# Edge weights, segment scans and the rescaling factor placed in PSUM in the edge stage of a graph transformer

**Profiler page.** One profiled execution on the slowest core, in us unless ns is written; L12 is line 12 of the kernel. 1 busy time (PEld: TensorE's weight loads), 2 busy tenths in 40 slices (PEclk: granted clock), 3 DMA queues, 4 the chain that ended last, 5 costly groups with the idle time before them and its releaser, 6 DMA issues. The chain is left out here.

```text
span 7181.0 us, 97031 instructions
## 1 busy us (share of the span) xinstructions
PE 6204.1 (86%) x25396; PEld 4188.4 (58%) x25396; DVE 4778.0 (67%) x9039; ACT 3499.2 (49%) x7980; POOL 3013.3 (42%) x3027
## 2 busy tenths in 40 slices
PE   0888998989978899988997889999989756999999
PEld 0855555556676555555666655655556423666666
DVE  4588998965556899987454688999845584232223
ACT  0567777742245777775223577777622211222223
POOL 1177777730015777775001477777700131000000
PEclk9999999989988999998998999999999997999999
DMA  5777777730057777774003877777600201000000
GB/s 147 257 241 216 219 218 217 220 93 32 29 194 253 215 220 222 220 216 144 29 29 122 277 212 217 221 220 222 199 24 32 70 26 24 23 23 23 23 23 18
DMA packets 603202, 1010.75 MB, mean 141 GB/s; under 512 B 113687, under 2 KB 436723, under 8 KB 602835
## 3 DMA queue, kind: packets, MB, share of 16 engines
q0 software_dynamic: 207120, 674.60, 30.9%
q1 hardware_dynamic: 379107, 318.02, 14.9%
q10 hardware_dynamic: 16608, 13.97, 0.6%
HBM read 847.70 MB, written 158.62 MB: 140 GB/s over the span
## 5 line engine op out<-in xcount | busy, mean ns | idle before, releaser
L733 POOL DMA_INDIRECT arena<-scratch_rows,idx_key x2496 | 2680.0, 1074 | 829.7 <-issue 750.9
L818 PE MATMUL psum<-table,arena 128*128 x4992 | 1357.3, 397 | 81.0 <-ACT arena L750 63.5
L818 PEld LDWEIGHTS psum<-table,arena 128*128 128x128 f32 x4992 | 970.9, 198 | 246.1 <-issue 91.2
L832 PE MATMUL psum<-arena 128*128 128x264 f32 x2496 | 840.7, 420 | 266.3 <-issue 249.5
L381 POOL TENSOR_TENSOR arena<-arena 128x4 f32<-128x4 f32 x117 | 24.0, 205 | 2355.8 <-DVE arena L353 2355.8
L903 DVE TENSOR_TENSOR arena<-psum,arena 128x1024 f32<-128x1024 f32 x624 | 756.1, 1212 | 290.2 <-DMA arena<-scratch_rows,idx_key 260.9
L770 ACT COPY table<-psum 128x264 f32 x1248 | 464.4, 372 | 949.9 <-PE psum L836 948.8
L836 PE MATMUL psum<-arena 128*128 128x264 f32 x2496 | 921.2, 452 | 0.0
L757 ACT ACTIVATE arena<-iota_row,keycol 128x128 bf16<-128x128 f32 x2496 | 794.8, 392 | 0.0
L916 DVE TENSOR_TENSOR arena<-arena 128x1024 f32<-128x1024 f32 x624 | 756.9, 1213 | 0.3
L909 DVE TENSOR_REDUCE arena<-arena 128x32 f32<-128x1024 f32 x624 | 752.3, 1206 | 0.5
(11 more groups left out here) (208 smaller groups left out, 8223.2 us busy)
## 6 DMA issues: line engine op xcount, KB each, us to landing
scratch_rows<-arena SPq DMA_DIRECT2D x294, 384.0 KB, 3.0
arena<-scratch_keyrow SPq DMA_DIRECT2D x624, 128.0 KB, 4.1
arena<-scratch_rows,idx_key POOLq DMA_INDIRECT x2496, 4.2
arena<-scratch_state SPq DMA_DIRECT2D x52, 512.0 KB, 3.8
scratch_state<-arena SPq DMA_DIRECT2D x39, 512.0 KB, 2.9
arena<-scratch_state POOLq DMA_DIRECT2D x147, 128.0 KB, 3.2
arena<-scratch_masks SPq DMA_DIRECT2D x156, 96.0 KB
arena<-in_x SPq DMA_DIRECT2D x1, 6656.0 KB, 21.6
```

The lines of the kernel that those rows point to most:

```text
L733: pool.indirect_dma_start(out=slots(n)[:, q, 0:KV], out_offset=None, in_=dram.rows, in_offset=bass.IndirectOffsetOnAxis(ap=k.idx_key[:, m: ...
L818: t = pe.matmul(k.psum[:, 2 * (n % 2) + q // 2, (q % 2) * D:(q % 2 + 1) * D], pick_t[n % 2][:, q, :], k.queries[:, ds(blocks[q], 1), :].re ...
L832: pe.matmul(k.psum[:, A_BANK + pair, 0:RW], pick[n % 2][:, 2 * pair, :], rows[:, 0], start=True, stop=True)
```

**Timings so far.**

| | us |
|---|---|
| median of three runs (lowest, highest) | 7189.68 (7187.45, 7192.55) |
| profiled execution, and its span | 7182.54, 7181.0 |
| TensorE busy | 6204.1 (86%) |
| VectorE busy | 4778.0 (67%) |
| ScalarE busy | 3499.2 (49%) |
| GpSimd busy | 3013.3 (42%) |

**Task.**

```python
for l in range(3):                                   # H = 8 heads of HD = 32, D = 256, N = 6250 nodes
    scores = jnp.sum(Q[dst] * kt, axis=-1) / scale   # kt: key of the source, transformed by edge type
    scores = scores * mu[l].T[edge_type]
    m = jax.ops.segment_max(scores, dst, num_segments=N)
    m = jnp.maximum(m, -1000000000.0)
    e = jnp.exp(scores - m[dst])
    s = jax.ops.segment_sum(e, dst, num_segments=N)
    w = e / (s[dst] + 1e-10)
    agg = jax.ops.segment_sum(V[src] * w[..., None], dst, num_segments=N)
    ...
```

**Patch.** Edge weights, the two scans, the joined maxima and the decay factor get places in the PSUM bank `MISC`; ScalarE writes the exponentials of a window twice, into PSUM for VectorE's weighing and into the ring for TensorE's sums. Operations of VectorE that read two tensors from SBUF then read one from PSUM. The small products of TensorE, and the steps of VectorE that they feed, take other places in their engines' order; `weigh`, `fade`, `spread_gap` and `subtract` get additional waits.

```diff
@@ -656,14 +656,16 @@
     masks = [a.take([3, P], BF16) for _ in range(3)]
     hot = [a.take([P]) for _ in range(3)]
     scores = [a.take([P]) for _ in range(2)]
-    both, most = a.take([2 * P]), a.take([P])
-    less = both[:, 0:P]
+    less, most = a.take([P]), a.take([P])
     ends, heads, enter = a.take([2, SC]), a.take([2, SC]), a.take([2])
     hand = [a.take([2, SC + 2]) for _ in range(2)]
     later = [x.rearrange("p a v -> p (a v)")[:, SC + 1:2 * SC + 2] for x in hand]
-    gap, diag, decay = a.take([1]), a.take([H]), a.take([H])
-
-    turned_at, ends_at, heads_at, most_at, factor_at = 0, P, P + 32, P + 64, 2 * P + 64
+    gap, diag = a.take([1]), a.take([H])
+
+    turned_at, most_at, weights_at, ends_at, heads_at, factor_at, decay_at = 0, P, 2 * P, 3 * P, 3 * P + 32, 3 * P + 64, 3 * P + 72
+
+    def misc(at, count, parts=P):
+        return k.psum[0:parts, MISC, at:at + count]
 
     def slots(n):
         return ring[:, 4 * (n % RING):4 * (n % RING) + 4, :]
@@ -680,7 +682,7 @@
             skip_runtime_bounds_check_because="a visit's block is its number less its tile's, 0 to BLK - 1")[1]
 
     names = "away apart pick_t expanded multiplied reduced weighed picked summed added carried cleared weights_in " \
-        "turned scanned spread chain_in chained handed masked entered joined most most_t less weights " \
+        "turned scanned spread chain_in chained handed masked entered joined most most_t less weights written " \
         "gap diag spread_gap decay rescaled " + \
         " ".join([f"kv{j}" for j in range(RING)] + [f"cols{j}" for j in range(4)] + [f"window{j}" for j in range(3)])
     with stage(nc, "edges", names, True) as (block, s):
@@ -772,6 +774,7 @@
 
             def exponents(c):
                 act.wait_ge(s["less"], c + 1)
+                act.activation(misc(weights_at, P), less, ACT.Exp, scale=-1.0).then_inc(s["weights"], 1)
                 first = 4 * c % RING
                 split = min(4, RING - first)
                 for lo, hi in ((0, split), (split, 4)):
@@ -780,13 +783,14 @@
                         ins = act.activation(ring[:, at:at + 4 * (hi - lo), KV:KV + H],
                                              less[:, lo * 4 * H:hi * 4 * H].rearrange("p (v h) -> p v h", h=H),
                                              ACT.Exp, scale=-1.0)
-                ins.then_inc(s["weights"], 1)
+                ins.then_inc(s["written"], 1)
 
             def fade(c):
                 act.wait_ge(s["spread_gap"], c)
+                act.wait_ge(s["weighed"], 4 * c + 1)
                 if c >= 2:
                     act.wait_ge(s["rescaled"], c - 1)
-                act.activation(decay, k.psum[:, MISC, factor_at:factor_at + H], ACT.Exp, scale=-1.0).then_inc(s["decay"], 1)
+                act.activation(misc(decay_at, H), misc(factor_at, H), ACT.Exp, scale=-1.0).then_inc(s["decay"], 1)
 
             for n in range(-2, NQ + LAG):
                 old = n - LAG
@@ -826,6 +830,8 @@
                 if pair == 0:
                     pe.wait_ge(s["picked"], n + 1)
                     pe.wait_ge(s["weighed"], n + 1)
+                    if n % 4 == 0:
+                        pe.wait_ge(s["written"], n // 4 + 1)
                 if p >= 2:
                     pe.wait_ge(s["added"], p - 1)
                 rows = slots(n)[:, 2 * pair:2 * pair + 2, D:KV + H]
@@ -864,6 +870,7 @@
 
             def spread_gap(c):
                 pe.wait_ge(s["diag"], c)
+                pe.wait_ge(s["weights"], c + 1)
                 pe.matmul(k.psum[:, MISC, factor_at:factor_at + H], hot[c % 3][0:H], diag[0:H],
                           start=True, stop=True).then_inc(s["spread_gap"], 1)
 
@@ -871,28 +878,28 @@
             row = loaded(mybir.EngineType.PE, 0, slice(0, 6))
             for n in range(-1, NQ + LAG):
                 old = n - LAG
-                c, at = divmod(n - 3, 4)
+                c, at = divmod(n - 4, 4)
                 has = 0 <= c < VK
                 if old >= 0:
                     gather_up(2 * old, row[4])
-                if has and at == 2:
-                    to_visits(c)
-                if n + 1 < NQ:
-                    expand(n + 1, row, 0)
-                if old >= 0:
-                    gather_up(2 * old + 1, row[5])
-                if n + 1 < NQ:
-                    expand(n + 1, row, 1)
-                if n + 2 < ROWS:
-                    row = loaded(mybir.EngineType.PE, n + 2, slice(0, 6))
                 if has and at == 0:
                     turn_scores(c)
                 if has and at == 1:
                     to_heads(c)
                 if has and at == 2:
                     turn_most(c)
-                if has and at == 3 and c:
+                if n + 1 < NQ:
+                    expand(n + 1, row, 0)
+                if old >= 0:
+                    gather_up(2 * old + 1, row[5])
+                if has and at == 1:
+                    to_visits(c)
+                if has and at == 2 and c:
                     spread_gap(c)
+                if n + 1 < NQ:
+                    expand(n + 1, row, 1)
+                if n + 2 < ROWS:
+                    row = loaded(mybir.EngineType.PE, n + 2, slice(0, 6))
 
         @block.vector
         def _(dve):
@@ -910,10 +917,14 @@
                                   keys(n).rearrange("p q (h d) -> p q h d", h=H), AX, ALU.add).then_inc(s["reduced"], 1)
 
             def weigh(n):
-                if n % 4 == 0:
-                    dve.wait_ge(s["weights"], n // 4 + 1)
+                c, at = divmod(n, 4)
+                if at == 0:
+                    dve.wait_ge(s["weights"], c + 1)
+                    if c:
+                        dve.wait_ge(s["spread_gap"], c)
                 rows = slots(n)[:, :, D:KV].rearrange("p q (h d) -> p q h d", h=H)
-                dve.tensor_tensor(rows, rows, along(slots(n)[:, :, KV:KV + H], 3, HD), ALU.mult).then_inc(s["weighed"], 1)
+                by = misc(weights_at + 4 * at * H, 4 * H).rearrange("p (q h) -> p q h", h=H)
+                dve.tensor_tensor(rows, along(by, 3, HD), rows, ALU.mult).then_inc(s["weighed"], 1)
 
             def add(p, block):
                 dve.wait_ge(s["summed"], p + 1)
@@ -931,29 +942,27 @@
                 dve.wait_ge(s["carried"], 8 * c)
                 dve.wait_ge(s["added"], 8 * c)
                 row = k.sums[:, ds(block, 1), 0:D].rearrange("p a (h d) -> p (a h) d", h=H)
-                dve.tensor_tensor(row, row, along(decay, 2, HD), ALU.mult)
+                dve.tensor_tensor(row, along(misc(decay_at, H), 2, HD), row, ALU.mult)
                 row = k.sums[:, ds(block, 1), D:RW].rearrange("p a h -> p (a h)")
-                dve.tensor_tensor(row, row, decay, ALU.mult).then_inc(s["rescaled"], 1)
+                dve.tensor_tensor(row, misc(decay_at, H), row, ALU.mult).then_inc(s["rescaled"], 1)
 
             def scan_tiles(c):
                 dve.wait_ge(s["turned"], c + 1)
                 dve.wait_ge(s_window[c % 3], 32 * (c // 3 + 1))
-                if c:
-                    dve.wait_ge(s["weights"], c)
-                dve.tensor_tensor_scan(both[:, 0:P], masks[c % 3][:, 0, :], k.psum[:, MISC, turned_at:turned_at + P], -BIG,
+                dve.tensor_tensor_scan(misc(turned_at, P), masks[c % 3][:, 0, :], misc(turned_at, P), -BIG,
                                        ALU.add, ALU.max).then_inc(s["scanned"], 1)
 
             def scan_back(c):
                 dve.wait_ge(s["scanned"], 2 * c + 1)
-                dve.tensor_tensor_scan(both[:, P:2 * P][:, ::-1],
+                dve.tensor_tensor_scan(misc(most_at, P)[:, ::-1],
                                        masks[c % 3].rearrange("p a s -> p (a s)")[:, 1:P + 1][:, ::-1],
-                                       both[:, 0:P][:, ::-1], -BIG, ALU.add, ALU.max).then_inc(s["scanned"], 1)
+                                       misc(turned_at, P)[:, ::-1], -BIG, ALU.add, ALU.max).then_inc(s["scanned"], 1)
 
             def spread_ends(c):
                 dve.wait_ge(s["scanned"], 2 * c + 2)
                 if c:
                     dve.wait_ge(s["chain_in"], c)
-                dve.scalar_tensor_tensor(ends, along(both[:, P - 1:P + 1], 2, SC), -1.0e9, along(k.own[:, :], 1, 2),
+                dve.scalar_tensor_tensor(ends, along(misc(most_at - 1, 2), 2, SC), -1.0e9, along(k.own[:, :], 1, 2),
                                          ALU.max, ALU.mult).then_inc(s["spread"], 1)
 
             def chain(c):
@@ -983,19 +992,21 @@
 
             def join(c):
                 dve.wait_ge(s["entered"], c + 1)
+                dve.scalar_tensor_tensor(misc(most_at, P), masks[c % 3][:, 1, :], enter[:, 0:1], misc(most_at, P),
+                                         ALU.add, ALU.max).then_inc(s["joined"], 1)
+
+            def join_back(c):
+                dve.wait_ge(s["joined"], c + 1)
                 if c:
                     dve.wait_ge(s["most_t"], c)
```

(35 more changed lines are left out.)

**Predicted.** GpSimd was taken to bound the edge stage at 5.56 us a block, afterwards VectorE at 5.03 plus 0.18 = 5.21 us; 0.35 us x 624 blocks gains 220 us, hence 6970 us, range 6870 to 7090 us.

**After the run.** The kernel now needs 4.0% more time.

The changed kernel took 7479.39 us (median of 4 runs, 7456.36 to 7492.02), the kernel before 7188.57 us beside it: ratio 1.0401, 95% interval 1.0374 to 1.0428. It is 291 us slower. The forecast was 6970 us. Most of the loss lies in the edge stages: in the two profiled executions, also 291 us apart, the three of them, each from its first product of queries and keys to its last, take 3428 us before and 3700 us after, 272 us more.

What follows compares the result with a forecast made beforehand.

Steps and rivals of the forecast that it cites:

- GpSimd freed by the operands' place: Edge stage: gathers take 1.82 us during the weighing product, otherwise 0.95; some 0.54 us a block looks like GpSimd held up.
- The size of that term: Edge stage: blocks fall from 5.56 to 5.21 us, a gain of 0.35 us x 624 blocks = 220 us.
- the 5.56 us that the forecast started from: Edge stage before the change: time per block of four visits, from 647 gathers issued in 900 us.
- Then VectorE binds: Edge stage after the change: VectorE needs 5.03 us a block against GpSimd's undisturbed 5.0 us, so VectorE sets the pace.
- VectorE's other waits: Edge stage: the 0.18 us a block of VectorE's 0.54 us idle that is no wait for gathers, added to 5.03.
- The opposite that the forecast named: Weighing of every fourth block: new waits stall 1.8 us in each of 156 groups, 280 us, ending at 7250; slower 0.06.

**Why the prediction was wrong.**

**The main cause.** The forecast was 6970 us. The change made the kernel slower because it moved the small products of TensorE, and VectorE's steps around them, to places where the two engines wait for each other in every group of four blocks: VectorE's waits for these products grew from 14.8 to 118.8 us in 900 us of the first edge stage. With all the operands of the change in PSUM, but the old order of both engines and the weights in another bank, the kernel took 7023.6 us, against 7479.39 us as changed and about 7190 us before; with the weights in that bank and the new order it took 7424.18 us. With the new order and the old operands in SBUF it took 7509.75 us.

**GpSimd freed by the operands' place: right.** The forecast read from the rows that GpSimd's gathers are held up while VectorE's weighing reads two SBUF tensors. With the weighing alone fed from PSUM the mean gather fell from 1085 to 945 ns in the same 900 us, and the kernel from 7193.4 to 7023.4 us. A gather's row numbers lie in SBUF. The Trainium skill states the mechanism on its page "SBUF — State Buffer", section "Who interferes with whom": VectorE with two SBUF inputs contends with a GpSimd instruction that reads SBUF. The traces agree: the longest gather in 400 to 1400 us took 2054 ns before, and 959 ns with the change. Of the 499 gathers before that took over 1 us, 481 overlapped a weighing product; those that overlapped none took 0.95 us in the mean.

**The size of that term: somewhat too large.** 220 us were forecast and 170 us measured with the weighing alone from PSUM. A block of the first edge stage took 900 us / (686/4) = 5.25 us, not 5.21; VectorE then waits 25.5 us of 900 for the decay factor, where it had waited 0.2 us. And the 5.56 us that the forecast started from, read in a part of the first stage, is a little above the mean of all three stages, 5.52 us before and 5.24 us with the weighing alone from PSUM: 0.28 us a block were gained, not 0.35. The clock, whose mean in 400 to 1400 us rose from 0.97 to 1.00, has no part in the gain that the trace shows: in the three stages of the kernel before, groups that ran wholly at 2.4 GHz took 22.2 us in the mean and those with a stretch at 1.2 GHz 22.1 us, against 21.0 us with the weighing alone from PSUM.

**"Then VectorE binds": the step that failed.** The sum set GpSimd's 5.0 us against VectorE's 5.03 us a block and kept VectorE's other waits as they were, 0.18 us. In the old order that holds: with the weighing alone from PSUM VectorE is busy 948.84 us of 1000. In the changed kernel no engine binds: VectorE is busy 849 us of 1000, and each block holds (1000 - 849.29) us / (673/4) = 0.90 us of its idle time. The diff moved all five small products: three from the end of one block into the next, where VectorE uses them at once, one behind a further sum and half an expansion, one ahead of half an expansion. The forecast priced none of those moves. What binds is the chain from VectorE to TensorE and back: 3.13 us of VectorE's waits a group, in five places, that is 0.78 us a block, where the forecast had kept 0.18 us.

**The opposite that the forecast named: right in kind, too narrow.** It named the weighing's wait for the spread of the factor, 1.8 us in each of 156 groups. The trace shows 40.3 us in the 38 groups of 900 us, 1.06 us a group, a third of VectorE's waits for small products. With the weights moved to a bank that the small products do not write, where that wait falls away, the kernel still took 7424.18 us, because TensorE is late in that block anyway: VectorE then waits 36.5 us of 900 for an expansion and a sum, where it had waited 0.9 us. The steps of a group's second block, which chain the maxima from visit to visit by two small products, weigh most: putting those alone back to their old places brought it from 7424.18 to 7100.93 us.

**The clock: not in the sum at all.** VectorE's waits in the second block, 0.30 and 0.80 us, put off the weighing and leave TensorE idle for 1.64 us, and in 24 of 41 groups the granted clock behind it is 1.2 instead of 2.4 GHz for some 3 us, so that the third block takes 7.14 us or more instead of 5.55. Keeping TensorE at work in that idle time, with a half expansion made twice, gave 183 us back (7296.47 us, mean granted clock 1.00 in 400 to 1400 us instead of 0.95).

**The account,** by runs: from about 7190 us before, minus 170 for the operands; plus 77 for the new places of transposed scores and maxima, subtraction and spread; plus 323 for the new places of the second block's steps; plus 55 for the weights in the same bank as the small products. That is 7475 us, against 7479 measured; the terms are differences between successive runs, so they have to add up, and how the loss is divided among them belongs to this order of steps. The kernel before took 7180 to 7193 us beside these runs, so each term is good to some 10 us. The halved clock, 183 us, is contained in the last two terms, not added to them: with the second block's steps put back the mean granted clock in 400 to 1400 us is 1.00.

**Why the order was changed with the operands** can be read from the code: the weighing of every block then reads the bank that the small products write, and the new places and waits let TensorE write only when VectorE is not weighing. The Trainium skill, page "PSUM — Partial Sum Buffer", section "PSUM bank collisions raise a hardware error", says that two engines must not use one bank and quadrant at once. No run here shows a collision. That the operands do not need the new order is shown: weights in unused columns of the bank of the even sums, read only between two of its sums, kept the old order and the gain.

**What to carry to other kernels.**

When a diff moves work and also its place in the engines' order, price each hand-over by itself: which step stands between giving a value away and taking it back, and how long it is. A product of 0.4 us cost 0.8 us of waiting here because it was put behind half an expansion and a sum that TensorE does first; in its old place the wait was 0.2 us. A buffer's bank is part of its price: choose one whose writers are already ordered against its readers, and the order of the rest can stay.

**What the runs showed of the hardware.**

An idle time of TensorE of 1.64 us was followed by some 3 us at 1.2 GHz, in 24 of 41 groups; in the run that shortened that idle time to 0.78 us the granted clock fell in one place of 400 to 1400 us, right at the start. So waits of VectorE of under one microsecond each were paid a second time in the next block: 1.59 us in each of the groups concerned (7.14 - 5.55).

A gather that is held up does not hold up VectorE: all 624 weighing products before took between 1.20 and 1.28 us, and VectorE was idle ahead of them for 0.3 us in all, while gathers took up to 2.05 us in 400 to 1400 us. So the record shows no other source of the operands' gain than the gathers. Left open is why the idle time of 1.64 us lowered the clock in some groups and not in others.
